# Query and key stores of the first phase issued by ScalarE on its own queue

### Which function is being tuned?

```python
x = x + attn_a(layernorm(x), Wk, Wv, Wo, gate, freqs)
#   k = exp(1j*10*(x@Wk)); v = x@Wv; out = cumsum terms of v with rotors and with k
x = x + layernorm(x) @ sign(weight).T
x = x + attn_b(layernorm(x), Wq, bq, Wk, bk, Wv, bv, Wo, bo)
#   Q = x@Wq.T+bq, K = x@Wk.T+bk, V = x@Wv.T+bv, 16 heads of 64, causal softmax, @Wo.T+bo
x = x + layernorm(x) @ sign(weight).T
```

### Which lines change?

In the first phase ScalarE waits, after each eviction of a query or key block, for its own write, and issues the store itself, on its own queue. SyncE's program loses these stores; in round 3 its early loads for attention b, which stood between the query stores, follow one another directly. The eight query stores of the last chunk, in the second phase, stay on SyncE.

```diff
-            def store_qk(j, b):
-                s.dma_start(out=(q_s if b < 8 else k_s)[j][:, (b % 8) * 512:(b % 8) * 512 + 512],
-                            in_=QKST[:, (b % 4) * 512:(b % 4) * 512 + 512]
-                            ).then_inc(d_st[b % 4], 16)
...
-            def store_k(j, b):
-                s.wait_ge(a_k, j * 8 + b + 1)
-                store_qk(j, 8 + b)
...
                     if k == 2:
                         keep_w(5)
-                    for b in range(8):
-                        store_k(k - 2, b)
                     load_w(5 * k - 2)
...
-                for b in range(8):
-                    s.wait_ge(a_q, j * 8 + b + 1)
-                    store_qk(j, b)
-                    if k == 3 and b >= 2:
-                        early(b - 2)
+                for i in range(4 if k == 3 else 0):
+                    early(i)
                 load_w(5 * k + 1)
-            for b in range(8):
-                store_k(2, b)
             load_w(17)
...
                 s_.activation(QKST[:, (b % 4) * 512:(b % 4) * 512 + 512], PJ4[b % 4],
                               AF.Identity, bias=VECS[:, b:b + 1]
                               ).then_inc(a_q if b < 8 else a_k, 1)
+                s_.wait_ge(a_q if b < 8 else a_k, j * 8 + b % 8 + 1)
+                s_.dma_start(out=(q_s if b < 8 else k_s)[j][:, (b % 8) * 512:(b % 8) * 512 + 512],
+                             in_=QKST[:, (b % 4) * 512:(b % 4) * 512 + 512]
+                             ).then_inc(d_st[b % 4], 16)
```

More of the change, by code:

```diff
@@ L448, in piece @@
                     s.wait_ge(v_e, m + 1)
-                    store_qk(3, t)
+                    s.dma_start(out=q_s[3][:, t * 512:t * 512 + 512],
+                                in_=QKST[:, (t % 4) * 512:(t % 4) * 512 + 512]
+                                ).then_inc(d_st[t % 4], 16)
                 if m == 47:
```

### Where does the old version spend its time?

The page is one execution under the profiler, slowest core; times in us unless marked ns, Lnnn a source line. Parts: engine busy times, 40 slices in busy tenths (PEclk is TensorE's granted clock), DMA queues, the critical chain, the costliest instruction groups (busy, mean ns, idle before and its releaser), DMA issues.

```text
span 989.9 us, 14565 instructions; the slowest of 8 cores (984.8 to 989.9 us)
## 1 busy us (share of the span) xinstructions
PE 805.9 (81%) x4096; PEld 343.2 (35%) x4096; DVE 629.7 (64%) x1002; ACT 598.2 (60%) x833; POOL 202.3 (20%) x345
## 2 busy tenths in 40 slices
PE   1574587689995889968879899988988989988967
PEld 1221233234442344423333344433333333333323
DVE  6799989967799677987408964465435432552263
ACT  3498474564565554652234666678888788888800
POOL 2002111311112120111004421152223213430010
PEclk9868698899998899998899999999999999999999
DMA  8959545477673559623789214230211021001102
GB/s 199 212 101 206 83 169 86 160 212 155 185 204 105 182 161 181 200 89 115 214 261 330 76 72 149 107 102 7 82 63 55 11 86 64 23 1 43 43 2 85
DMA packets 43006, 120.81 MB, mean 122 GB/s; under 512 B 3504, under 2 KB 22960, under 8 KB 39728
## 3 DMA queue, kind: packets, MB, share of 16 engines
q1 hardware_dynamic: 32528, 105.19, 33.0%
q0 software_dynamic: 10400, 14.68, 10.7%
HBM read 97.32 MB, written 39.32 MB: 138 GB/s over the span
## 4 chain that ended last, share of the span: by engine, by line
PE 47%; DVE 21%; issue 11%; ACT 11%; DMA 6%; POOL 2%; DVEq 1%; SPq 1%; ACTq 0%; POOLq 0%
PE PTR L633 12%; PE PJB L838 9%; DVE R L952 5%; ACT XNS L1413 4%; PE PKV L626 4%; PE PJA L633 4%; PE PJB L633 3%; PE PTR L626 3%; PE PKV L815 3%; PE PJA L815 3%; PE PJA L626 3%; DMA q_s<-R 3%; DMA X<-x 2%; PE PJB L626 2%; DVE X L1122 1%
## 5 line engine op out<-in xcount | busy, mean ns | idle before, releaser
L1413 ACT ACTIVATE XNS<-PKV 128x1024 bf16<-128x1024 f32 x128 | 130.6, 1021 | 51.6 <-PE PKV L815 51.6
L626 PE MATMUL PKV<-R 128*128 128x512 bf16 x512 | 133.9, 420 | 34.1 <-DVE R L930 29.7
L838 PE MATMUL PJB<-XNS,R 128*128 128x512 bf16 (+3 forms) x640 | 144.9, 349 | 9.5 <-DVE X L1123 8.7
L633 PE MATMUL PTR<-RING,XNS 128*128 128x512 bf16 x384 | 96.9, 388 | 9.6 <-DVE XNS L1155 9.6
L596 POOL TENSOR_SCALAR_AFFINE_SELECT XNS<-XNS 128x256 bf16<-128x256 bf16 x128 | 53.9, 433 | 230.8 <-ACT XNS L1413 195.9
L1413 ACT ACTIVATE XNS<-PJA 128x1024 bf16<-128x1024 f32 x96 | 98.2, 1023 | 0.0
L626 PEld LDWEIGHTS PKV<-R 128*128 128x128 bf16 x512 | 53.6, 106 | 109.7 <-issue 62.4
L633 PE MATMUL PJA<-RING,XNS 128*128 128x512 bf16 x192 | 56.5, 461 | 41.5 <-ACT XNS L1249 36.3
L838 PEld LDWEIGHTS PJB<-XNS,R 128*128 128x128 bf16 x640 | 59.6, 98 | 76.1 <-issue 19.8
L641 PE MATMUL PTR<-IDENTB,LNB 128*128 128x128 bf16 x512 | 42.6, 233 | 39.6 <-DVE LNB L1010 20.3
L1283 ACT ACTIVATE R<-PKV,CNT 128x512 f32<-128x512 f32 x32 | 21.9, 684 | 84.5 <-PE PKV L626 84.2
(11 more groups left out here) (126 smaller groups left out, 1402.6 us busy)
## 6 DMA issues: line engine op xcount, KB each, us to landing
X<-x SPq DMA_DIRECT2D x16, 512.0 KB, 9.8
RING<-wsg_s SPq DMA_DIRECT2D x4, 2048.0 KB, 12.7
x_s<-X SPq DMA_DIRECT2D x12, 512.0 KB, 3.2
RING<-woa_s SPq DMA_DIRECT2D x3, 2048.0 KB, 12.2
RING<-wvb_s SPq DMA_DIRECT2D x3, 2048.0 KB, 10.9
RING<-wq_s SPq DMA_DIRECT2D x3, 2048.0 KB, 11.6
RING<-wkb_s SPq DMA_DIRECT2D x3, 2048.0 KB, 10.0
RING<-x_s SPq DMA_DIRECT2D x12, 512.0 KB, 3.2
```

Of the source, the lines that this page charges most:

```text
L626: ins = t_.matmul(out, w[:, i * 1024 + c0:i * 1024 + c0 + 128], src[:, i * 512:i * 512 + 512], start=(i == 0), stop=(i == 7))
L633: ins = t_.matmul(out, src[:, i * 512 + t * 128:i * 512 + t * 128 + 128], w[:, i * 1024 + h * 512:i * 1024 + h * 512 + 512], start=(i == 0 ...
L838: ins = t_.matmul(PO2[h][:, q0:512], VS[kt // 4][:, va + h * 64:va + h * 64 + 128], pb[:, h * 512:h * 512 + nq], start=(i == 0), stop=(i = ...
L1413: s_.activation(pb, ps[:], AF.Exp, scale=0.125).then_inc(a_exp, 1)
```

### How long did it take before?

| what | value |
|---|---|
| median of 3 runs | 994.23 us (992.0 to 994.69) |
| profiled execution: its time / span of the slowest core | 991.4 us / 989.9 us |
| spans of the 8 cores | 984.8 to 989.9 us |
| busy: PE, DVE, ACT, POOL | 81%, 64%, 60%, 20% |
| chain that ended last, by engine | PE 47%, DVE 21%, issue 11%, ACT 11%, DMA 6% |
| of the chain, stores of query blocks (q_s<-R) | 3% |
| ScalarE's waits for query stores, whole span | 25.1 us in 7 waits, longest 9.2 us |
| of those, 195 to 470 us / 470 to 516 us | 4.2 us in 2 / 21.0 us in 5 |
| query store, issue to landing | min 1.8, median 5.4, max 24.4 us |

### What was expected?

Phase 1 was taken as bound by TensorE, except for store transfers in the chain at the end of chunk 3's body. 9.3 - 0.8 = 8.5 us; 994.2 - 8.5 = 985.7 us, 8 times in 10 between 980.5 and 993.0.

### Faster or slower?

Slower: a run takes 0.98% more time than it did.

The changed kernel took 1003.08 us (median of 6 runs, 996.56 to 1010.52) against 994.46 us before: ratio 1.0098, 95% interval 1.0063 to 1.0133. Measured once more in the experiments it took 1002.03 us, ratio 1.0059 (1.0038 to 1.0081). It is slower, by 0.6 to 1.0%. The profiled execution took 998.62 us; its cores span 988.5 to 996.7 us. The comparisons leave out runs in which the cores of a die show a lower clock, and since the slowest core of two of the first six runs (1006.76 and 1010.52 us) showed a granted clock of 0.911 and 0.913, against 0.925 to 0.934 in the other four, the second measurement is the safer one.

The account below looks back on a forecast made before the run.

Parts of the forecast that it names:

- The forecast gain: End of phase 1: of at most 12.8 us, 9.3 us come back; 8.5 us remain after ScalarE's price of 0.8 us.
- What bounds the stretch: End of chunk 3's body: 30.8 us of stores in the chain; attention could start near 501.1 us, not 513.88.
- some waits of a few us for a slot, 3.5 us in sum: End of phase 1: with stores out from behind SyncE's loads, ScalarE's remaining slot waits total 3.5 us, leaving 9.3 us.
- a fair quarter of the bytes: End of phase 1: a store every 1.74 us is 75 GB/s, a quarter of the engines' 289 and 324 GB/s.
- SyncE will even issue its early loads sooner: End of phase 1: SyncE's early loads go out sooner, no longer standing between the stores; no size of its own.
- about 0.8 us of them shows: The two earlier chunks: 32 issues on ScalarE lie beside a chain on TensorE; about 0.8 us shows.
- The 1.2 us for an eviction with its issue: Phase 1, ScalarE: 0.7 us eviction becomes 1.2 us with 0.32 us issue and 0.2 us wait, under TensorE's 1.74 us.
- Attention behind it should shift as a whole: After phase 1: attention moves as a whole with its start; no size of its own.
- The rival: End of phase 1: loads starve the second queue, 48 issues add 6 us: 1000 us; slower by over 0.3%: 0.08.

### Why was the prediction wrong?

The prediction was 985.7 us; the kernel took 1003.08 us, and 1002.03 us when run again, against 994.5 and 995.3 us before. **The main cause of the loss is a load that the moved stores used to hold back.** SyncE issues in program order, and at the end of phase 1 a 2 MB load of value weights, with 2.5 MB of keys and values for attention right behind it, stood behind the key stores, so behind ScalarE's last eviction. Without the stores it waits for TensorE alone and is issued while up to four blocks still wait for a slot, that is for a store. With one wait added that puts it behind the last eviction again, the kernel took 997.67 us beside 1002.03 us on the same chip, 4.3 us less by the ratios, whose intervals do not touch; from the first measurement of each (997.44 and 1003.08 us, ratios 1.0022 and 1.0098) it would be 7.6 us. The time is that of the slowest core, and the load makes late cores: in the two profiled executions one and two cores of eight start attention at 522 to 523 us; with the load held none starts after 519.8. Why only some cores are hit stays open.

**The forecast gain did not come, because the loads beside the stores, and not the queue they stood in, made ScalarE wait.** In the stretch at the end of phase 1, from the first query block (about 474 us) to the start of attention, ScalarE waited 23.0 us for stores before and 23.4 us after, as the mean of eight cores. With the stores on their own queue and every load behind the same eviction as before it was 21.4 us, and with the loads held back until the last eviction it was nothing.

Point by point:

- *What bounds the stretch.* The prediction read 30.8 us of stores in the chain between the first query block and attention, and 15 blocks of 1.74 us, so at most 12.8 us to come back. That stores hold the evictions is borne out: with the loads held back the last eviction ended at 503.8 us or earlier, at TensorE's pace. That attention could then start near 501 us is not shown: in that kernel attention waited for its own loads, which were held too, and started at 510.7 to 514.5 us. (The loads that the prediction put at 512 KB to 2 MB are 128 KB to 2 MB in this stretch.)
- *The failed step: "some waits of a few us for a slot, 3.5 us in sum", which was to leave 9.3 us of gain.* Core 2 of the changed kernel, not a late one, waited 23.4 us for slots in this stretch (21.7 for query stores, 1.7 for key stores). Even with every load kept behind the same eviction as before, the mean over the cores was 21.4 us, and the kernel took 996.18 us. The sum took a fair quarter of the bytes for the stores. They didn't get it. From 505 to 521 us on core 6 of the changed kernel (queue: packets, MB, share of 16 engines' time):

```profile
q1 hardware_dynamic: 639, 5.50, 88.0%
q10 hardware_dynamic: 777, 0.70, 12.7%
...
RING<-wvb_s SPq DMA_DIRECT2D x1, 2048.0 KB, 10.2
...
k_s<-R ACTq DMA_DIRECT2D x4, 128.0 KB, 9.9
```

  ScalarE's queue moved more packets than SyncE's, but of 0.9 KB against 8.6 KB (0.70 MB by 777, 5.50 by 639): 44 GB/s in 16 us, where a store for every block needs 75. A 128 KB store took 9.9 us, as long as a 2 MB load. In the kernel with the loads held back it took 1.9 us. That the engines take the queues in turn, packet by packet, fits these counts; no run here varied the packet size. The Trainium skill, DMA: Bandwidth & Descriptors, section "Queues, rings and completion order", says that an engine goes round its queues at packet granularity; the counts fit that, as far as a packet of the trace is a packet of the page. Its section "Issuing engines are not separate DMA queues" says that issuing from several engines saves only the sequencer's time; the landing times here agree that nothing else was saved, with a median of 8.6 us for a query store of phase 1 after the change (core 6) and 6.6 before (core 3).
- *"SyncE will even issue its early loads sooner".* This came about and cost nothing that can be measured: keeping the early key, query and value loads behind the evictions as well gave 996.18 us, no measurable gain over holding the last load alone. What the prediction missed is that last load, which it does not mention.
- *ScalarE's price, "about 0.8 us of them shows".* Mis-sized: with only the 32 stores of chunks 0 and 1 on ScalarE, and the end of phase 1 as before, the kernel took 996.63 us, ratio 1.0033, about 3 us. The 1.2 us for an eviction with its issue was right (1.24), but the same eviction without it takes 0.57 us from start to start, not 0.7. What was missed is that evictions come in groups of four with ScalarE's other work of the round behind them. Before, core 3, four evictions and the next head group's step:

```profile
397.12 1.25 ACT L1317 ACTIVATE R<-PJA,VECS 128x512 bf16<-128x512 f32 x2
398.25 1.26 ACT L1317 ACTIVATE R<-PJB,VECS 128x512 bf16<-128x512 f32 x2
400.24 0.69 ACT L1283 ACTIVATE R<-PKV,CNT 128x512 f32<-128x512 f32 x1 [0.73 <-PE PKV L626]
```

  After, core 6:

```profile
399.70 0.67 ACT L1303 ACTIVATE R<-PJA,VECS 128x512 bf16<-128x512 f32 x1
400.44 0.33 ACTq L1307 DMA_DIRECT2D k_s<-R  x1
400.93 0.69 ACT L1303 ACTIVATE R<-PJA,VECS 128x512 bf16<-128x512 f32 x1 [0.56 <-ACT R L1303]
...
403.69 0.69 ACT L1303 ACTIVATE R<-PJB,VECS 128x512 bf16<-128x512 f32 x1 [0.83 <-ACT R L1303]
...
404.93 0.69 ACT L1269 ACTIVATE R<-PKV,CNT 128x512 f32<-128x512 f32 x1 [0.56 <-ACT R L1303]
```

  The group, with the issue behind its last eviction, holds ScalarE for 5.2 us in place of 2.4, and the step behind it, which had waited 0.73 us for TensorE, now waits for ScalarE. The chain of waits shows the same: from 391 to 402 us before (core 3) it runs on TensorE alone, and after (core 6) it runs through the four evictions and their issues, from 399.8 to 404.8 us.

  The first eviction of the last stretch came 1.9 us later on average in one profiled execution and 2.5 us in the other.
- *"Attention behind it should shift as a whole".* Right, with the other sign: 474.5 us from its start to the end, before 476.0.
- *The rival.* "The loads, now in one unbroken burst, starve the second queue as they blocked the first, nothing comes back": nothing came back, as it says, and the kernel took 1003 us against the 1000 given; a slowdown had a chance of 0.08. But its reason is not the one shown: the unbroken burst of early loads cost nothing measurable, and with those loads spaced as before nothing came back either. Its price was ScalarE's issues alone, not the load that ran ahead, so that its time lies near the measured one partly by luck.

Added up from the measured ratios: about 2 us (0.16 to 0.22%) stay when the last load is held, of the size that ScalarE's issues showed by themselves; about 4.3 us (7.6 by the first measurement) are the last load and the two behind it; the forecast 9.3 us of gain were not there, because beside the loads the stores landed no sooner from a queue of their own. What was not tried is smaller packets for the loads, or stores of longer rows.

### What carries over to other kernels?

A store that waits in a queue behind loads may look late because of the queue; look first at the share of the DMA engines in that stretch. With the engines full, as here, a second queue shares the same engines, and stores of 1 KB rows came off badly against loads of long rows. And an instruction taken out of an in-order program takes its wait along: list every later instruction that stood behind it, and say what it now waits for.

### What did the runs show of the hardware?

- On two busy queues the packets came about one for one (777 to 639 in 16 us) while the bytes came 1 to 8; a 128 KB store in rows of 1 KB took 9.9 us (median of four) beside 4.5 MB of loads and 1.9 us without loads.
- ScalarE that waits for its own write and then issues a transfer stands idle 0.56 us between two evictions that otherwise follow each other at 0.57 us start to start: 1.24 us, of which the issue is 0.33.
- After the late wait of core 6 TensorE's granted clock was 0.50 from 515 to 525 us, that is 1.2 of 2.4 GHz, after 2.59 us of work in the 10 us before.
